# Hyperbolic chunk chain by an identity, byte masks, a two-bank maximum pass and first rows by TensorE in a four-layer graph network kernel

## The edit

- The chain of a hyperbolic chunk uses artanh(min(tanh n, m)) = min(n, artanh m): the first tanh and the artanh (a logarithm and a series) are gone, one tanh is left.
- Masks are stored as bytes, not bf16; four half tiles come back in one load, not two. `IN_PASS` takes 8, 8, 8, 8, 10 and 3 pairs beside the chunks.
- In the maximum pass `adj @ h` alternates between PSUM banks 2 and 3, the projection of the weights between banks 0 and 1 with two buffers for its input; a tile is freed once its mask is made (if no entry is negative); the projections' order moves by three tiles.
- The three first rows of edge values are spread over the partitions by TensorE (a matmul of a broadcast column with the identity) and copied by ScalarE, in place of a store and three broadcasts.
- The heads pass has a semaphore of its own for the weights, which only TensorE waits for.
- The constant vector's norm and tanh move from behind the edge pass into it.

```diff
+MAXDEPTH = math.atanh(MAXNORM)
...
-        no_edge, not_positive_edge = (at(R + 80 + 4 * i, HALF, dt=BF16) for i in range(2))
+        no_edge, not_positive_edge = (at(R + 80 + 4 * i, HALF, dt=U8) for i in range(2))
...
-        not_positive = [at(R + o, HALF, dt=BF16) for o in (56, 60, 64, 68, 72, 76, 98, 102)]
+        not_positive = [at(R + o, 4, N // 4, dt=U8) for o in (56, 60, 64, 68, 72, 76, 98, 102)]
...
-        hw_c, hT_t = sb("hw_c", [P, HEADS * C]), sb("hT_t", [P, P])
+        hw_c = sb("hw_c", [P, HEADS * C])
+        hT_t = [sb("hT_t", [P, P]), half_ident]
...
-        mask_d = nc.dram_tensor("mask_d", (STEPS, P, HALF), BF16, kind="Internal").ap()
+        mask_d = nc.dram_tensor("mask_d", (STEPS, P, HALF), U8, kind="Internal").ap()
...
-        IN_PASS = {q: 7 for q in range(2, Q - 1)}
+        IN_PASS = {2: 8, 3: 8, 4: 8, 5: 8, 6: 10}
         IN_PASS[Q - 1] = 3
...
-                        sp.dma_start(hw_ring[n % HRING], hw_d[n % T]).then_inc(heads_loaded[n % HRING], 16)
+                        sp.dma_start(hw_ring[n % HRING], hw_d[n % T]).then_inc(weights_loaded[n % HRING], 16)
...
                         .then_inc(S[signal], 16)
 
-            for h in range(HEADS):
-                pool.dma_start(e_bc[:, h, :], e_d[h, 0:HALF].partition_broadcast(P)).then_inc(first_row_loaded[h], 16)
             pool.wait_ge(S["flag_ready"], 1)
 
 
...
                 pool.wait_ge(S["hw_copied"], t + 1)
                 pool.dma_start(hw_d[t], hw_c[:]).then_inc(S["hw_stored"], 16)
 
+            def load_turned(t):
+
+                if t >= 2:
+                    pool.wait_ge(S["hw_ready"], t - 1)
+                pool.dma_start(hT_t[t % 2][:], hT_d[:, t * P:(t + 1) * P]).then_inc(turned_loaded[t % 2], 16)
+
             pool.wait_ge(S["hT_stored"], 16)
-            pool.dma_start(hT_t[:], hT_d[:, 0:P]).then_inc(S["hT_loaded"], 16)
+            load_turned(0)
             for q in range(Q):
...
+                        pool.wait_ge(S["odd_mask_ready"], n // 2 + 1)
                         pool.dma_start(mask_d[n], not_positive_edge).then_inc(S["odd_mask_stored"], 16)
...
                         pool.dma_start(sup_d[:, q * CH:(q + 1) * CH], sup_c).then_inc(S["support_stored"], 16)
                     if g % 2 == 0 and n:
-                        t = n // 2
-                        pool.wait_ge(S["hw_ready"], t)
-                        pool.dma_start(hT_t[:], hT_d[:, t * P:(t + 1) * P]).then_inc(S["hT_loaded"], 16)
+                        load_turned(n // 2)
                     elif n > 1:
...
-                        pool.wait_ge(S["mask_used"], n - G + 1)
-                    part, t = n // PART, 2 * (n % PART)
+                        pool.wait_ge(S["mask_used"], 2 * (n - G + 1))
+                    part, t = n // G, 4 * (n % G)
                     first_at, cols = stored_at(part // 2, t), slice(part % 2 * SPAN, (part % 2 + 1) * SPAN)
-                    pool.dma_start(not_positive[n % G].rearrange("p (a j) -> p a j", a=2),
-                                   mask_d[first_at:first_at + 2, :, cols].rearrange("a p j -> p a j")).then_inc(mask_loaded[n % G], 16)
+                    pool.dma_start(not_positive[n % G], mask_d[first_at:first_at + 4, :, cols].rearrange("a p j -> p a j"))\
+                        .then_inc(mask_loaded[n % G], 16)
 
...
             load_masks(0, G)
-            made = 0
-            for part in range(PARTS):
-                spread_sources(part)
-                done = sum(IN_PASS.get(q, 0) for q in (2 * part + 2, 2 * part + 3)) + (1 if part == 2 else 0)
-                if part < PARTS - 1:
-                    load_masks(G + made, G + made + done)
-                    made += done
-            load_masks(G + made, STEPS)
+            spread_sources(0)
+            load_masks(G, G + 8)
+            spread_sources(1)
+            load_masks(G + 8, 2 * G + 8)
+            spread_sources(2)
+            load_masks(2 * G + 8, 3 * G + 5)
+            spread_sources(3)
+            load_masks(3 * G + 5, STEPS // 2)
             spread_targets(0, "first_dst_loaded")
             spread_targets(1, "dst_loaded")
...
...
                     if g == 2 and q:
                         edge_columns(q - 1)
             edge_columns(Q - 1)
+
+            def spread_first_row(k):
+                h, b, bank = k // B, k % B, banks[k % 6]
+                if k >= 6:
+                    pe.wait_ge(S["rows_copied"], k - 5)
+                for i in range(B):
+                    col = h * T + B * b + i
+                    last = pe.matmul(bank[:, i * P:(i + 1) * P], nmf[:, 0, col:col + 1].broadcast_to([P, P]), ident[:],
+                                     start=True, stop=True)
+                last.then_inc(S["rows_spread"], 1)
+
+            pe.wait_ge(S["sums_copied"], 2 * Q)
+            pe.wait_ge(S["edge_values_scaled"], 1)
+            for k in range(HEADS * B):
+                spread_first_row(k)
             for part in range(2):
                 pe.wait_ge(S["edge_values_scaled"], part + 1)
...
+            def project_weights(t):
+
+                pe.wait_ge(turned_loaded[t % 2], 16 * (t // 2 + 1))
+                if t >= 2:
+                    pe.wait_ge(S["hw_copied"], t - 1)
+                pe.matmul(banks[t % 2][:, 0:HEADS * C], hT_t[t % 2][:], gw, start=True, stop=True).then_inc(S["hw_ready"], 1)
+
             pe.sem_inc(S["support_copied"], 1)
             for q in range(Q):
 
-                pe.wait_ge(S["support_copied"], q + 1)
+                if q >= 2:
+                    pe.wait_ge(S["support_copied"], q)
                 for g in range(G):
-                    pe.wait_ge(loaded[4 + g % 4], 16 * (used[PASS_MAX] + 2 * q + g // 4 + 1))
+                    pe.wait_ge(loaded[4 + g % 4], 16 * (landed[PASS_MAX] + 2 * q + g // 4 + 1))
                     if g == q:
                         pe.wait_ge(S["diagonal_ready"], q + 1)
                     for b in range(B):
                         t = B * g + b
-                        last = pe.matmul(banks[2][:], H[:, t, :], groups[4 + g % 4][:, b, :], start=(t == 0), stop=(t == T - 1))
+                        last = pe.matmul(banks[2 + q % 2][:], H[:, t, :], groups[4 + g % 4][:, b, :], start=(t == 0), stop=(t == T - 1))
                     last.then_inc(freed[4 + g % 4], 1)
-                    if g % 2 == 0:
-                        t = (G * q + g) // 2
-                        pe.wait_ge(S["hT_loaded"], 16 * (t + 1))
-                        if t:
-                            pe.wait_ge(S["hw_copied"], t)
-                        pe.matmul(banks[1][:, 0:HEADS * C], hT_t[:], gw, start=True, stop=True).then_inc(S["hw_ready"], 1)
+                    if g % 2 and G * q + g >= 3:
+                        project_weights((G * q + g - 3) // 2)
                     if G * q + g == T + 11:
                         turn_row_factors(0)
 
+            project_weights(T - 1)
             pe.wait_ge(S["support_copied"], Q + 1)
             pe.wait_ge(S["hw_copied"], T)
...
                 n = k // HEADS
                 if h == 0:
-                    pe.wait_ge(heads_loaded[n % HRING], 32 * (n // HRING + 1))
+                    pe.wait_ge(weights_loaded[n % HRING], 16 * (n // HRING + 1))
...
                 act.activation(sums[NEG0:NEG0 + VC, cols], banks[(4, 1)[q % 2]][NEG0:NEG0 + VC, :], ACT.Copy,
                                accum_out=negatives[NEG0:NEG0 + VC, q:q + 1]).then_inc(S["sums_copied"], 1)
+                if q == 1:
+                    row_root(s, 13, 13)
+                elif q == 3:
+                    row_tanh(s, 14, 14)
+            for k in range(HEADS * B):
+                h, b = k // B, k % B
+                act.wait_ge(S["rows_spread"], k + 1)
+                act.activation(e_bc[:, h, b * CH:(b + 1) * CH], banks[k % 6][:], ACT.Copy).then_inc(S["rows_copied"], 1)
             act.wait_ge(S["edge_rows_turned"], 1)
             act.activation(edge_rows, banks[7][0:HEADS * T, 0:2 * P], ACT.Copy).then_inc(S["edge_rows_ready"], 1)
...
-                act.activation(hw_c[:], banks[1][:, 0:HEADS * C], ACT.Copy).then_inc(S["hw_copied"], 1)
+                act.activation(hw_c[:], banks[t % 2][:, 0:HEADS * C], ACT.Copy).then_inc(S["hw_copied"], 1)
 
...
-                act.activation(sup_c, banks[2][:], ACT.Copy).then_inc(S["support_copied"], 1)
+                act.activation(sup_c, banks[2 + q % 2][:], ACT.Copy).then_inc(S["support_copied"], 1)
 
...
                 row_root(s4, 5, 6)
-                row_tanh(s4, 8, 8)
-                row_log(s4)
+                row_tanh(s4, 5, 8)
                 if q % 2 == 0 and q:
                     source_rows(q // 2 - 1)
-                row_tanh(s4, 8, 8)
                 root(2, q)
                 act.wait_ge(S["ln_factors"], q + (Q + 1))
...
+
+                dve.wait_ge(S["const_loaded"], 16 * N_LOADS)
+                tt(bsum[:], bi[:], bh[:], ALU.add)
+                ts(bsum[:], bsum[:], 0.5, None, ALU.mult)
```

(128 more changed lines are left out.)

45 lines of the change are left out of this document (9 added, 36 removed).

## The computation

```python
# layer 0, one of 3 heads (diagonal of adj removed)
e_plus  = leaky_relu(concat([hp, hm]) @ a)          # hp, hm: positive and negative neighbours' sums
att = where(adj > 0, e_plus[None, :], NEG_INF); att = where(adj < 0, e_minus[None, :], att)
support += softmax(att, axis=1) * adj @ hW          # then two GRU cells
# layer 1, hyperbolic
h = proj(mobius_add(proj(mobius_matvec(weight, x)), hyp_bias))
support_t = adj @ logmap0(h)
h = proj(expmap0(support_t))                        # tanh(n) * u / n, norm at most 1 - 1e-5
xt = relu(logmap0(h))                               # artanh(norm) * p / norm
out = proj(expmap0(xt))
# layer 2, attention with the mask adj > 0
s = leaky_relu(a_src[None, :] + a_dst[:, None]) * mask
e = exp(s - max(s, axis=1)) * mask
out = elu((e / sum(e, axis=1)) @ h)
# layer 3, spectral
out = adj @ (exp(-evals * t) * (adj.T @ x))
```

## Baseline

| | before |
|---|---|
| median of 3 runs | 2715.03 us (2712.47 to 2715.46) |
| profiled execution, its own time | 2716.87 us |
| its span in the trace | 2715.2 us |
| PE (TensorE) busy | 2227.3 us, 82% |
| DVE (VectorE) busy | 1921.4 us, 71% |
| ACT (ScalarE) busy | 1518.4 us, 56% |
| HBM traffic | read 611.92 MB, written 46.33 MB |

### Profiler output for the unedited kernel

One profiled execution on the slowest core, in us unless ns is written; L12 is line 12 of the kernel. 1 busy time (PEld: TensorE's weight loads), 2 busy tenths in 40 slices (PEclk: granted clock), 3 DMA queues, 4 the chain that ended last, 5 costly groups with the idle time before them and its releaser, 6 DMA issues.

```text
span 2715.2 us, 18820 instructions
## 1 busy us (share of the span) xinstructions
PE 2227.3 (82%) x6136; PEld 976.6 (36%) x6136; DVE 1921.4 (71%) x2337; ACT 1518.4 (56%) x1638; POOL 189.4 (7%) x293
## 2 busy tenths in 40 slices
PE   5774555655579999999999769991499989999998
PEld 3221222222234444444445534441133324444443
DVE  7886999999879888888985553888999993000000
ACT  3005889999877777777775734431588883000000
POOL 1001111111100000000000000112100000000000
PEclk9557777777789999999999879995699999999999
DMA  9999888889846333333313048997566667989994
GB/s 328 387 388 364 306 342 347 349 342 396 320 143 230 118 126 114 126 119 123 126 40 124 1 155 305 377 393 255 194 227 214 203 201 252 307 296 299 305 314 161
DMA packets 189714, 659.52 MB, mean 243 GB/s; under 512 B 14064, under 2 KB 26832, under 8 KB 146480
## 3 DMA queue, kind: packets, MB, share of 16 engines
q1 hardware_dynamic: 161408, 551.89, 58.0%
q0 software_dynamic: 28208, 106.43, 10.3%
HBM read 611.92 MB, written 46.33 MB: 242 GB/s over the span
## 4 chain that ended last, share of the span: by engine, by line
PE 64%; DVE 19%; SPq 5%; DMA 5%; issue 3%; ACT 3%; POOL 0%; DVEq 0%; POOLq 0%; ACTq 0%
PE bank L677 24%; PE bank L866 16%; DVE arena L1585 12%; PE bank L772 8%; PE bank L820 7%; SPq L289 5%; PE bank L825 2%; DMA arena<-in_adj 2%; DMA mask_d<-arena 2%; PE bank L654 1%; DVE arena L1785 1%; DVE arena L1562 1%; DVE arena L1909 1%; PE bank L695 1%; PE bank L696 1%
## 5 line engine op out<-in xcount | busy, mean ns | idle before, releaser
L677 PE MATMUL bank<-arena 128*128 128x512 f32 x1536 | 662.3, 594 | 15.4 <-DVE arena L1648 15.4
L1585 DVE CUSTOM_DVE_ANT_0 arena<-arena 128x2048 f32<-128x2048 bf16 x192 | 435.7, 2318 | 17.7 <-DVE arena L1585 7.6
L866 PE MATMUL bank<-arena 128*128 128x512 f32 x1024 | 442.0, 592 | 0.3 <-ACT arena L1207 0.3
L1648 DVE TENSOR_TENSOR arena<-arena 128x2048 f32<-128x2048 f32 x192 | 433.3, 2283 | 3.2 <-ACT arena L1055 2.0
L677 PEld LDWEIGHTS bank<-arena 128*128 128x128 f32 x1536 | 292.8, 191 | 384.6 <-issue 384.6
L1011 ACT ACTIVATE arena<-arena 128x2048 f32<-128x2048 f32 x192 | 383.8, 2000 | 32.1 <-DVE arena L1585 19.2
L654 PE MATMUL bank<-arena 128*128 128x512 f32 x512 | 267.7, 680 | 124.3 <-ACT arena L992 111.1
L1044 ACT ACTIVATE arena<-arena 128x2048 f32<-128x2048 f32 x128 | 244.4, 1911 | 150.6 <-DVE arena L1637 150.5
L1924 DVE TENSOR_TENSOR arena<-arena,bank 128x512 f32<-128x512 f32 x8 | 5.3, 686 | 418.8 <-PE bank L840 418.8
L866 PEld LDWEIGHTS bank<-arena 128*128 128x128 f32 x1024 | 193.4, 190 | 238.3 <-issue 237.7
L820 PE MATMUL bank<-arena 128*128 128x512 f32 x512 | 238.1, 608 | 24.0 <-DVE arena L1909 23.9
(11 more groups left out here) (263 smaller groups left out, 2206.0 us busy)
## 6 DMA issues: line engine op xcount, KB each, us to landing
arena<-in_adjT SPq DMA_DIRECT2D x384, 1024.0 KB, 6.4
arena<-in_adj SPq DMA_DIRECT2D x128, 1024.0 KB, 6.6
mask_d<-arena POOLq DMA_DIRECT2D x64, 512.0 KB, 7.7
arena<-mask_d POOLq DMA_DIRECT2D x64, 512.0 KB, 6.9
arena<-hw_d SPq DMA_DIRECT2D x64, 192.0 KB, 2.3
arena<-e_d POOLq DMA_DIRECT2D x6, 1024.0 KB, 12.4
hw_d<-hw_c POOLq DMA_DIRECT2D x32, 192.0 KB, 6.1
arena<-nm_d POOLq DMA_DIRECT2D x6, 1024.0 KB, 10.0
```

What stands on the lines that cost most here:

```text
L677: last = pe.matmul(banks[B * half + b][:], hw_ring[n % HRING][:, h * C:(h + 1) * C], probs[k % 4][:, b * CH:(b + 1) * CH], start=(t == 0 a ...
L866: last = pe.matmul(banks[spec_banks[half][b]][:], stationary[:, t, :], ring[slot][:, b * CH:(b + 1) * CH], start=(t == 0), stop=(t == T - 1))
L1585: v.tensor_tensor_reduce(logits[k % 3], mask, e_row, FAR_UNIT, FAR, ALU.add, ALU.min, NMF[:, col:col + 1])\
L1648: v.tensor_tensor(probs[k % 4], probs[k % 4], ring[k // HEADS % HRING], ALU.mult)\
```

## Forecast, written ahead of the run

Matrix loads bound the start, VectorE the maximum pass and hyperbolic tail, TensorE the heads and hyperbolic passes. Savings of 5 + 2 + 15 + 6 + 19 = 47 us gave 2668 us, between 2648 and 2692.

## Timing with the edit

Run time went down by 1.5%.

| | before | after |
|---|---|---|
| median of 4 runs each, same chip | 2714.11 us (2712.47 to 2715.46) | 2671.86 us (2669.52 to 2674.56) |
| ratio after / before | | 0.9845, 95% interval 0.9828 to 0.9862 |
| span of the profiled execution | 2715.2 us | 2672.9 us |

A forecast was written before the change was run, and what follows sets the result against it.

The forecast's parts named there:

- 7 us at the start: Start of the maximum pass: constant vector's chain moved into the edge pass saves 5 us, first rows by TensorE 2 us.
- 15 us of waits in the maximum pass: Maximum pass: two banks, earlier freeing and half the stored bytes remove 15 of 20 us of VectorE's tile-load and mask-store waits.
- 6 us at the seam into the heads pass: Into the heads pass: VectorE drops its 9.8 us weights wait; first tile ready when weights land, saving about 6 us.
- 19 us in the tail of the hyperbolic pass: Tail: 14 fewer half-tile maxima about 16 us, shorter last chain 5 us, 2 us given back: 19 us.
- Bytes cost VectorE what bf16 costs: Maximum pass: byte operands leave 192 maxima at 2318 ns and 32 masks at 1223 ns.
- The case that would have made the kernel slower (2760 us): Bytes lose VectorE's fast form: masks 2300 ns, maxima +10%, adding 35 + 44 + 14 us against 47; slower had chance 0.05.
- These 16 and 5 us: Hyperbolic tail: 58 half-tile maxima become 44, about 16 us; tanh and artanh leave the last chunk's chain, 5 us.
- the move of ten pairs into the seventh chunk: Hyperbolic pass: ten pairs of maxima in the seventh chunk, waiting for their broadcast, may give back 2 us.
- TensorE paces the chunks, so a shorter chain gains nothing inside the pass: Hyperbolic pass: TensorE sets the pace, so the shorter chain gains nothing there; it saves 5 us only in the tail.

## Review

### Why the prediction was right, and where its steps missed

The change took 42 us off a kernel of 2714 us (2671.9 us, ratio 0.9845, interval 0.9828 to 0.9862); 2668 us had been forecast, as 7 us at the start, 15 us of waits in the maximum pass, 6 us at the seam into the heads pass and 19 us in the tail of the hyperbolic pass.

**The main cause** is three places where VectorE stands on the path: it waits less for tile loads in the maximum pass (13.7 us), has fewer row maxima left behind the last chunk of the hyperbolic pass (with the shorter chain 15.2 us), and gets through the start of the maximum pass earlier (9.4 us, read at the seventh maximum). The seam gave 4.8 us. That the sum came within 5 us of the forecast is in part luck: the start gave 2.4 us more than forecast, through terms that the forecast did not have, and the three other terms together 6.3 us less.

**VectorE paces the maximum pass, and its waits there can go: right in size, partly wrong in the cause.** The forecast was 15 of 20 us of waits on tile loads and on mask stores, by two banks, earlier freeing and half the stored bytes. The pass, from the seventh to the last maximum, became 13.7 us shorter (15.4 against the mean of four traces with this code), but all of what went was the wait on tile loads, 13.7 us before and none after; the wait on mask stores stayed (6.7 us before, 7.6 after). And of the three causes one carried most of it: with one PSUM bank for `adj @ h` again, and the weights' projection back at its old place, the pass took 497.8 us, against 486.0 to 488.7 us in four traces with two banks. One queue loads TensorE's and VectorE's tiles in turn; with one bank it stood for 335 us waiting for tiles that TensorE had not freed, and VectorE's tiles stood behind. With two it stood for 30 us. TensorE waited 131 us of that pass for ScalarE's copy of the bank, 17 to 20 us each time, and each of VectorE's waits of over 1 us for a tile load ended 14.6 to 15.8 us behind one of these. TensorE also waited 83 us for the projection's input, 10 us at most each time; what the projection's move is worth by itself was not run. With tiles freed late again the pass took 489.4 us, and with bf16 masks 490.0 us.

**Bytes cost VectorE what bf16 costs: right.** A mask of 128x2048 took 1223 ns as bf16 and 1223 ns as uint8, a masked maximum 2318 and 2330 ns; in the trace with bf16 masks in the changed kernel it was 2331 ns, so the 12 ns are not the type's. The Trainium skill, page "DVE: opcode table, instruction layouts, handler registers and perf-mode slots", section "Perf-mode slots", has it that a one-source instruction with an fp8 or fp32 stream reaches the normal rate and the rate of two elements per cycle with two ports. The trace agrees, for uint8 in place of the fp8 that the page names: the mask instruction is at 1223 ns, where two-source work on as many elements takes 2283 ns. The case that would have made the kernel slower (2760 us) needed masks and maxima that take longer on bytes, and did not come.

**The start: 7 us forecast, 9.4 us measured, and the split was wrong.** The forecast was 5 us for the constant vector's chain, which left the stretch between flag and branch, and 2 us for rows of edge values spread by TensorE. From the flag (211.31 and 206.49 us) to the first maximum (226.19 and 215.59) it is 14.9 us before and 9.1 after, 5.8 us less against 5 forecast. But the chain's move alone would have been worth little, for the rows would have come too late: with the rows by DMA and everything else changed, VectorE waited 7.42 us for the first of them, and the seventh maximum came 4.1 us later. In all three kernels what ends the wait ahead of the seventh maximum is the landing of the first mask store, at 246.30 us before, 240.94 with the rows by DMA and 236.82 after. From issue to landing that store took 20.0, 20.8 and 9.0 us; it landed 2.6, 1.3 and 1.4 us behind the last of the 1 MB broadcasts issued on its queue ahead of it, of which there were six, six and three. So the spread rows gave 4.1 us in place of 2, and part of it through this store, which the forecast did not have. The forecast had also missed 4.8 us: the flag itself comes that much earlier. The clearing of `sums`, 3.5 us of VectorE on the chain of waits before (from 30.75 us on, right ahead of the edge pass's first matmuls), was moved to GpSimd in the diff; the first edge matmul began at 37.6 us before and between 30.8 and 32.6 us in the traces with the clearing moved. How much of the 4.8 us the clearing brought was not isolated by a run. In return ScalarE's copies of the rows make its first exponential late, for which VectorE waits 1.98 us.

**The seam: 6 us forecast, 4.8 us measured.** VectorE's wait of 9.8 us for weights that only TensorE needs is gone, but the weights are not the new limit, as the forecast had it. VectorE issues nothing for 3.83 and 3.36 us behind the branch into the heads pass. Before, the DMA wait stood at that place; that the same stretch lay hidden in it is likely but not shown.

**The tail: 19 us forecast, 15.2 us measured in the profiled execution, 18 to 19 us in three others with the same code there** (346.4 us before; 331.3, and 328.4, 327.6 and 327.2 us). Fourteen half-tile maxima fewer are worth 16.0 us, and the shorter chain of the last chunk starts the rest 5.7 us earlier (264.1 to 258.4 us behind the start of the pass, with seven pairs beside each chunk as before). These 16 and 5 us were as forecast. (14 times 1.22, the forecast's working, is 17; the 16 come out of the row's busy time, 66.7 us for 58 maxima, or 1.15 us each.) What was sized too small is what the move of ten pairs into the seventh chunk gives back: 2 us forecast, 2.5 to 6.5 us found. Ten pairs beside the seventh chunk need the broadcast of new sources at once, wait up to 8.85 us for it and then run into the chain of the eighth.

**TensorE paces the chunks, so a shorter chain gains nothing inside the pass: right.** With the old chain the kernel took 2677.4 us (ratio 0.9867), some 6 us more and not 8 times the chain's 5.7 us; its eighth chunk's first matmul came 217.9 us behind the first chunk's, as in the changed kernel.

**What stays open:** whether earlier freeing and byte masks are worth 1 to 3 us each or nothing, what the move of the projection is worth by itself, and how much of the flag's 4.8 us comes from the clearing of `sums`.

### What to carry to other kernels

When one queue loads tiles for two engines in turn, an engine off the critical path can hold up the other's loads: ask what each slot in the queue waits for, and try a second accumulator for the slack engine before touching the busy one. Work moved ahead of a branch or behind a wait counts only as far as the next input is there; cost the move together with the arrival that comes next. A store that a buffer waits for can be that arrival: look at what was issued on its queue ahead of it. Work taken from a tail into the steps of a loop costs what it delays in the last step: look at what its inputs wait for there.

### What the runs showed of the hardware that was not expected

Behind the branch at the start of the maximum pass VectorE issued nothing for 5.5 to 5.8 us in all eight kernels, which the kernel before had already shown. New is the same at the start of the heads pass: in the seven kernels with the change VectorE stood idle there for 5.1 to 6.6 us, in one piece or two, with no semaphore to wait for in the profile. Such a stretch shows as "issue"; in the kernel before, where VectorE waited for a DMA at that place, it was not to be seen.

The first mask store on GpSimd's queue took 20.0 and 20.8 us from issue to landing where six broadcasts of 1 MB had been issued shortly before it, and 9.0 us where three had (9.8 us with bf16 masks, of twice the bytes).

Spreading three rows of 2048 values over the partitions took TensorE 13.69 us for 96 matmuls with f32 operands, beside ScalarE's copies. The granted clock was 0.50 from 205 to 209 us and 1.00 from 212 us on, and a matmul took 421 ns in the first of these stretches (the very first 552 ns) and 275 ns in the second. The same by store and broadcast had the first row at VectorE 7.4 us later.
